# Attention values gathered with the tokens streaming, in 16 small-tile products a batch

### What is the reference?

```python
levels = running bracket level of each token, clipped to 0..31      # x: (8, 512) token ids
h  = level_emb[levels] * 0.15                                       # (8, 512, 256)
qkv = layernorm(h) @ w_attn                                         # 16 heads of 16
wei = softmax(causal(q @ k.T * 16 ** -0.5));  y = wei @ v           # per head
h  = h + y @ w_proj
h  = h + bit_linear(silu(depthwise_conv(bit_linear(layernorm(h), w1))), w2)
```

### Which lines change?

The roles of the two operands are swapped. The values become the weights, in blocks of 64 rows (two heads x 32 levels) by 32 columns, and 512 tokens stream: 8 products for a batch, each on a tile of its own of 64 rows by 32 columns, each row half into its own bank. Another 8 products of the same size stream the same data against `den_blk`, blocks of ones, so that each of the 128 rows has its own sum. The result stands with channels on partitions, so `turn_y` and `put_yt` are gone. VectorE now inverts 128x512 sums and multiplies 128x512, twice a batch. The rows of `w_proj` are put in the matching order on the host. In the loop the whole gather stands behind the first two score columns.

```diff
-        v_blk = sb("v_blk", [P, SC, QH * HD + QH], F32)
+        v_blk = sb("v_blk", [P, SC, QH * HD], F32)
+        den_blk = sb("den_blk", [P, QH * HD], F32)
...
-        rden = sb("rden", [P, TT, H], F32)
...
-        y_t = sb("y_t", [P, 2, 2, DC, P], F32)
+        rden = y_norm[:, 0, :, :].rearrange("p (j u) d -> p j (u d)", j=DC)
+        y_t = sb("y_t", [P, DC, T], F32)
...
-                w = QH * HD + QH
-                for c in range(SC):
-                    mm = nc.tensor.matmul(bank[4 + t % 2][:, c * w:(c + 1) * w], expo[r][:, c, t * P:(t + 1) * P],
-                                          v_blk[:, c, :], start=True, stop=True)
-                mm.then_inc(s["y_psum"], 1)
-
-            def turn_y(b, r, u):
...
+            def values(r, c, j):
+
+                rows, cols = slice(64 * j, 64 * (j + 1)), slice(32 * j, 32 * (j + 1))
+                return nc.tensor.matmul(bank[4 + j][32 * c:32 * (c + 1), :], v_blk[rows, c, cols], expo[r][rows, c, :],
+                                        start=True, stop=True)
+
+            def denominators(r, c, j, o):
+
+                rows, cols = slice(64 * j, 64 * (j + 1)), slice(32 * j, 32 * (j + 1))
+                return nc.tensor.matmul(o[32 * c:32 * (c + 1), :], den_blk[rows, cols], expo[r][rows, c, :],
+                                        start=True, stop=True)
+
+            def gather_values(b, r):
+
+                pe.wait_ge(s["weighted"], 2 * b + 1)
+                wait(pe, s["y_ready"], DC * b)
+                if b == 0:
+                    pe.wait_ge(s["half_weighted"], 1)
+                for c in range(SC):
+                    for j in range(2):
+                        values(r, c, j)
+                if b > 0:
+                    pe.wait_ge(s["h1_ready"], 2 * b)
+                    for c in range(SC):
+                        for j in range(2):
+                            mm = denominators(r, c, j, bank[6 + j])
+                    mm.then_inc(s["y_psum"], 2)
                 else:
-                    pe.wait_ge(s["y_ready"], TT * b + t - 1)
+                    pe.wait_ge(s["wscaled"], 1)
+                    for c in range(SC):
+                        mm = denominators(r, c, 0, bank[7])
+                    mm.then_inc(s["y_psum"], 1)
+                    pe.wait_ge(s["rden_ready"], 1)
+                    for c in range(SC):
+                        mm = denominators(r, c, 1, bank[7])
+                    mm.then_inc(s["y_psum"], 1)
...
             def project(b, u):
 
-                pe.wait_ge(s["yt_ready"], 2 * b + u + 1)
+                pe.wait_ge(s["y_ready"], DC * b + DC)
...
-                        mm = nc.tensor.matmul(o, y_t[:, u, t, j, :], wp[:, j, :], start=False, stop=(j == DC - 1))
+                        mm = nc.tensor.matmul(o, y_t[:, j, n:n + P], wp[:, j, :], start=False, stop=(j == DC - 1))
...
                 for half in range(2):
-                    for t in (2 * half, 2 * half + 1):
-                        if live[1]:
-                            gather_values(i + 1, 1 - par, t)
+                    if live[1] and half == 1:
+                        gather_values(i + 1, 1 - par)
...
-            def put_yt(b, u):
...
+            def normalise(b, j):
+
+                dve.wait_ge(s["y_psum"], j + 1 if b == 0 else DC * b + DC)
+                V.reciprocal(rden[:, j, :], bank[7 if b == 0 else 6 + j][:, :]).then_inc(s["rden_ready"], 1)
+                dve.wait_ge(s["rden_ready"], DC * b + j + 1)
+                wait(dve, s["h1_psum"], 2 * b)
+                V.tensor_tensor(y_t[:, j, :], bank[4 + j][:, :], rden[:, j, :], ALU.mult).then_inc(s["y_ready"], 1)
...
                 if live[1]:
-                    normalise(i + 1, 1 - par, 0)
-                    normalise(i + 1, 1 - par, 1)
+                    normalise(i + 1, 0)
                 if live[3]:
                     mark_levels(i + 3)
                 if live[1]:
-                    normalise(i + 1, 1 - par, 2)
-                    normalise(i + 1, 1 - par, 3)
+                    normalise(i + 1, 1)
```

More of the change, by code:

```diff
@@ L217, in build @@
             level_psum onehot_ready count_psum count_ready score_rows row_max_ready neg_hi_ready neg_lo_ready
-            neg_psum neg_ready score_cols exp_ready half_weighted weighted y_psum rden_ready y_ready yt_psum yt_ready h1_psum h1_ready
+            neg_psum neg_ready score_cols exp_ready half_weighted weighted y_psum rden_ready y_ready h1_psum h1_ready
             stats_ready stats_gate st_chain var_ready rstd_ready rows_gate xn_set xn_ready xn_max qs_chain up_scale lift_scale xr_ready
@@ L383, in score_cols @@
                                  start=False, stop=True).then_inc(s["score_cols"], 1)
[L385 to L393, removed]
-                else:
-                    pe.wait_ge(s["y_ready"], TT * b + t - 1)
-                w = QH * HD + QH
-                for c in range(SC):
-                    mm = nc.tensor.matmul(bank[4 + t % 2][:, c * w:(c + 1) * w], expo[r][:, c, t * P:(t + 1) * P],
-                                          v_blk[:, c, :], start=True, stop=True)
-                mm.then_inc(s["y_psum"], 1)
@@ L439, in attend @@
                     score_rows(i + 3, 1)
-                if live[1]:
-                    turn_y(i + 1, 1 - par, 0)
-                    turn_y(i + 1, 1 - par, 1)
                 for u in range(2):
@@ L483, in _ @@
             pe.wait_ge(s["v_ready"], QH + 1)
-            gather_values(0, 0, 0)
-            gather_values(0, 0, 1)
             turn_max(2)
[L487 to L491, removed]
+            gather_values(0, 0)
             pe.wait_ge(s["emb_split"], 6)
@@ L538, in turn_top @@
                 if b == 0:
-                    pe.wait_ge(s["yt_ready"], 2 * B)
+                    pe.wait_ge(s["y_ready"], DC * B)
                 for t in range(TT):
@@ L607, in feed @@
                     expand(i + 3, 2)
-            gather_values(B - 2, 0, 0)
             for c in range(SC):
                 score_cols(B - 1, c)
-            gather_values(B - 2, 0, 1)
+            gather_values(B - 2, 0)
             for c in range(4):
                 expand(0, c)
-            gather_values(B - 2, 0, 2)
-            gather_values(B - 2, 0, 3)
+            project(B - 2, 0)
             expand(0, 4)
             expand(0, 5)
-            turn_y(B - 2, 0, 0)
+            project(B - 2, 1)
             expand(0, 6)
[L621 to L624, removed]
+            gather_values(B - 1, 1)
             expand(0, 7)
-            gather_values(B - 1, 1, 1)
             expand(1, 0)
-            gather_values(B - 1, 1, 2)
             expand(1, 1)
             convolve(0)
-            gather_values(B - 1, 1, 3)
-            turn_y(B - 1, 1, 0)
             expand(1, 2)
-            turn_y(B - 1, 1, 1)
+            project(B - 1, 0)
             expand(1, 3)
             expand(1, 4)
-            project(B - 1, 0)
             turn_top(0)
@@ L685, in _ @@
                                  columns.unsqueeze(2).broadcast_to([P, QH, QH, L]), ACT.Copy).then_inc(s["picks_ready"], 1)
-            nc.scalar.activation(v_blk[:, :, QH * HD:], head4.unsqueeze(1).broadcast_to([P, SC, QH]),
-                                 ACT.Copy).then_inc(s["v_ready"], 1)
+            nc.scalar.activation(den_blk[:, :].rearrange("p (j d) -> p j d", d=HD),
+                                 head4.unsqueeze(2).broadcast_to([P, QH, HD]), ACT.Copy).then_inc(s["v_ready"], 1)
             act.wait_ge(s["xhat_tp"], 1)
@@ L776, in attend @@
                     exponent(i + 2, par, 3)
-                for u in range(2):
-                    if live[1]:
-                        put_yt(i + 1, u)
                 if live[0]:
@@ L808, in _ @@
             for u in range(2):
-                put_yt(0, u)
-            for u in range(2):
                 put_h1(0, u)
@@ L842, in silu @@
                 if b < 2:
-                    act.wait_ge(s["y_psum"], TT * (B - 1 + b))
+                    act.wait_ge(s["y_psum"], DC * (B - 1 + b))
                     act.wait_ge(s["wq_ready"], 2)
@@ L938, in _ @@
             silu(0, 0, 0)
-            put_yt(B - 2, 0)
             left_tap(0, 5)
-            put_yt(B - 2, 1)
             left_tap(0, 4)
@@ L963, in _ @@
             layer_norm(B - 2, 2)
-            put_yt(B - 1, 0)
             left_tap(1, 2)
@@ L969, in _ @@
             silu(1, 1, 0)
-            put_yt(B - 1, 1)
             middle_tap(1, 3)
@@ L1402, in _ @@
             negate_max(2)
-            for t in range(TT):
-                normalise(0, 0, t)
+            for j in range(DC):
+                normalise(0, j)
             count_group(1)
@@ L1512, in _ @@
             variance(B - 3)
-            normalise(B - 2, 0, 0)
-            normalise(B - 2, 0, 1)
+            normalise(B - 2, 0)
             left_outer(0, 0)
@@ L1518, in _ @@
             right_outer(0, 1)
-            normalise(B - 2, 0, 2)
+            normalise(B - 2, 1)
             right_outer(0, 2)
-            normalise(B - 2, 0, 3)
```

(8 more changed lines are left out.)

### Where does the old version spend its time?

The page is one execution under the profiler, slowest core; times in us unless marked ns, Lnnn a source line. Parts: engine busy times, 40 slices in busy tenths (PEclk is TensorE's granted clock), DMA queues, the critical chain, the costliest instruction groups (busy, mean ns, idle before and its releaser), DMA issues.

```text
span 257.0 us, 4255 instructions
## 1 busy us (share of the span) xinstructions
PE 238.7 (93%) x1383; PEld 151.4 (59%) x1391; DVE 219.6 (85%) x384; ACT 209.9 (82%) x362; POOL 171.6 (67%) x159
## 2 busy tenths in 40 slices
PE   7879999999999999999999787989989898998985
PEld 4633587676767676567666444554645555464863
DVE  4888889787877777575899989999999999999976
ACT  5756856777777777899999999999999999999720
POOL 3053605597988888498575977768778484886950
PEclk9999999999999999999999999999999999999999
DMA  5900000004040404001304040021200102020044
GB/s 180 380 0 3 1 0 3 1 0 84 0 82 4 83 0 82 3 1 27 57 0 82 3 83 1 0 52 33 82 1 21 65 0 82 3 82 0 18 150 163
DMA packets 22230, 12.26 MB, mean 48 GB/s; under 512 B 17232, under 2 KB 21584, under 8 KB 21952
## 3 DMA queue, kind: packets, MB, share of 16 engines
q1 hardware_dynamic: 22208, 11.99, 17.0%
HBM read 3.60 MB, written 4.19 MB: 30 GB/s over the span
## 4 chain that ended last, share of the span: by engine, by line
PE 55%; DVE 21%; ACT 12%; issue 8%; DMA 1%; SPq 1%; ACTq 0%; DVEq 0%; another core or an unknown queue 0%
PE bank L421 11%; PE bank L398 11%; DVE r L1436 10%; PE bank L518 9%; ACT hid L855 5%; PE bank L382 4%; ACT pre L831 4%; PE bank L361 3%; PE bank L570 3%; PE bank L408 3%; PE bank L381 3%; PE bank L541 2%; DVE pre L1416 2%; PE bank L419 2%; DVE pre L1426 1%
## 5 line engine op out<-in xcount | busy, mean ns | idle before, releaser
L518 PE MATMUL bank<-xs_t,w1t 128*128 128x512 f16 x256 | 60.9, 379 | 1.1 <-ACT hid L863 0.9
L1426 DVE SCALAR_TENSOR_TENSOR pre<-bank,cws,pre 128x511 f32<-128x511 f32 x56 | 39.9, 740 | 4.1 <-ACT pre L831 3.8
L831 ACT ACTIVATE pre<-bank,cb,cws 128x512 f32<-128x512 f32 x56 | 42.6, 794 | 0.8
L1127 POOL TENSOR_TENSOR pre<-pre,wa 128x511 f32<-128x511 f32 x24 | 30.0, 1273 | 19.5 <-DVE pre L1426 19.4
L518 PEld LDWEIGHTS bank<-xs_t,w1t 128*128 128x128 f16 x256 | 24.0, 98 | 30.2 <-issue 4.7
L1067 POOL TENSOR_TENSOR hid<-hid,count 128x1024 f32<-128x1024 f32 x15 | 35.1, 2358 | 7.8 <-ACT hid L720 7.8
L1436 DVE TENSOR_REDUCE r<-hid 128x512 f32<-128x4096 f32 x8 | 35.3, 4418 | 0.3 <-issue 0.3
L855 ACT ACTIVATE hid<-pre 128x1024 f32<-128x1024 f32 (+1 forms) x32 | 33.7, 1053 | 0.3 <-POOL pre L1127 0.3
L398 PEld LDWEIGHTS bank<-v_blk,hid 128*128 128x128 f32 x256 | 30.9, 192 | 3.7 <-issue 1.4
L421 PE MATMUL bank<-wp,y_t 128*128 128x256 f32 x128 | 32.0, 380 | 0.0
L398 PE MATMUL bank<-v_blk,hid 128*128 128x68 f32 x256 | 31.5, 274 | 0.2 <-DVE y_norm L1284 0.2
(11 more groups left out here) (162 smaller groups left out, 491.0 us busy)
## 6 DMA issues: line engine op xcount, KB each, us to landing
out<-h SPq DMA_DIRECT2D x7, 512.0 KB, 2.8
hid<-in_w SPq DMA_DIRECT2D x2, 1024.0 KB, 7.5
wa<-in_w_attn SPq DMA_DIRECT2D x1, 768.0 KB, 4.4
wp<-in_w_proj SPq DMA_DIRECT2D x1, 256.0 KB, 8.7
out<-h SPq DMA_DIRECT2D x1, 256.0 KB, 2.1
out<-h SPq DMA_DIRECT2D x2, 128.0 KB, 1.9
shared<-in_emb SPq DMA_DIRECT2D x1, 128.0 KB, 2.1
r<-in_ck SPq DMA_DIRECT2D x2, 64.0 KB, 2.0
```

The source lines that it names most:

```text
L518: mm = nc.tensor.matmul(bank[c % 4][:, :], w1t[:, j, c * P:(c + 1) * P], xs_t[:, b, a, :, j, :], start=(j == 0 and a == 0), stop=(j == DC ...
L831: nc.scalar.activation(pre[:, c % 4, :], bank[c % 4][:, :], ACT.Identity, bias=cb[:, c:c + 1], scale=cws[:, c, 1:2]).then_inc(tap_mid[c], 1)
L1127: nc.gpsimd.tensor_tensor(pre[:, c % 4, 1:T], pre[:, c % 4, 1:T], side[SIDE.index(c)][:, 1:T], ALU.add).then_inc(side_added[c], 1)
L1426: V.scalar_tensor_tensor(pre[:, c % 4, 0:T - 1], bank[c % 4][:, 1:T], cws[:, c, 2:3], pre[:, c % 4, 0:T - 1], ALU.mult, ALU.add).then_inc( ...
```

### What were the times without the change?

| | |
|---|---|
| time of the profiled execution | 258.75 us |
| its span | 257.0 us |
| TensorE matmul busy | 238.7 us (93%) |
| VectorE busy | 219.6 us (85%) |
| ScalarE busy | 209.9 us (82%) |
| GpSimd busy | 171.6 us (67%) |
| granted TensorE clock | 0.999 |
| L398, the gather's products, in the chain of waits | 11% |
| L421, the projection, in the chain of waits | 11% |
| L1284, normalise's multiply, 128x256 | 32 times, mean 424 ns |
| L1264, a row maximum over 128x512 | 24 times, mean 681 ns |
| L1255, the copy of the one-hot rows, 128x512 | 7 times, mean 682 ns |

### What was predicted before the run?

The prediction took a closed loop through projection, score columns, gather and normalising to bound the kernel, about 23 us a turn against 13.05. Its sum was 258.9 + 50 + 16 = 325 us; it predicted 322 us, 80% between 286 and 345.

### What happened to the run time?

The edit cost 25.1% of the run time.

The kernel takes 323.82 us (median of 4 runs, 322.82 to 324.6) against 258.87 us (median of 4, 258.81 to 258.98): a ratio of 1.2506, with a 95% interval from 1.2471 to 1.2541, or 65 us more.

What follows compares the result with a forecast made beforehand.

Steps and rivals of the forecast that it cites:

- The reciprocal's price: VectorE's normalising: a reciprocal of 512 elements at 154 ns plus 6 ns an element, an estimated 3.2 us, twice a batch.
- The way to a faster kernel that the prediction named: VectorE's reciprocal at 0.68 us and tiles fully overlapping: a turn of 11.5 us, kernel about 250 us; chance of faster 0.06.
- the prediction's own terms: One loop turn: projection to next gather 5.1 us, score columns 1.2, wait and hand-overs 1.3, gather 7, normalising 8.5.
- The closed loop: Loop turn: projection, score columns, wait for row maximum, gather and normalising end to end, about 23 us against 13.05.
- VectorE's part: Normalising before the projection: reciprocal and multiply 3.9 us twice, with a 0.68 us copy of one-hot rows between, 8.5 us.
- The gather's price: TensorE's gather: 16 float32 products, neighbours overlapping by half, some 0.43 us each, 7 us a batch.
- the case in which all tiles run at once: TensorE's gather with all tiles running at once: 2 us for the gather, the kernel near 295 us; no separate chance given.
- The clock: TensorE's projection to next gather, put at 5.1 us a turn; no fall of the clock was priced.
- The parts of the sum: Whole kernel: 10 us more in each of five turns, 50 us, plus some 16 us for first and last two batches.

### Why was the prediction right, and which of its steps was not?

**The cause.** The kernel became 65 us slower because VectorE now inverts 128x512 sums twice a batch, at 3.35 us each, between the gather and the projection, where TensorE has nothing left to do but wait. With those reciprocals replaced by copies of the same size (0.69 us each) the kernel took 279.35 us instead of 323.82. With such a reciprocal put twice a batch into the kernel before, and nothing else changed, it took 311.5 us instead of 259.3. Each of these two was executed once, and both effects are far larger than the 5.3 us by which executions of one kernel differed here at most.

**The reciprocal's price: right.** The three small reciprocals of the profile before (166 ns for 2 elements a partition, 178 for 4, 252 for 16) were put on a line of 154 ns plus 6 ns an element, which gave 3.2 us for 512; 3.35 us were measured. From 4 to 512 elements the slope is (3354 - 178) / 508 = 6.25 ns. The way to a faster kernel that the prediction named, with 250 us, priced the reciprocal like a row maximum of 512 elements, 0.68 us. It gave that case a turn of 11.5 us, but the prediction's own terms add up to 13.0 us (5.1 + 1.2 + 1.3 + 2.0 + 3.4), so no gain was to be had even there; with the reciprocals replaced by copies a turn at full clock took 13.04 us. The Trainium skill, "VectorE: DVE Perf Modes", "Walkthrough: the 8-slice pipeline in each mode", says that the reciprocal is an iterative divide with a repeat count of eight. By that rule it should cost well more than a copy; the traces agree, with 3354 ns against 687 ns for a copy of the same 128x512.

**The closed loop: right.** The prediction put the change's cost into a chain that nothing overlaps. It let the normalising of a batch, its projection, the next batch's score columns and the next gather stand end to end, at about 23 us a turn. The turn took 20.5 us, and the chain of waits runs through just these. VectorE's part, from the end of the gather to the first row maximum, had been put at 8.5 us and took 8.6.

**The gather's price: the step that failed.** The prediction had the second half of a float32 product wait for the first on its tile, and the next tile start only behind it, some 0.43 us a product and 7 us a batch for the 16 products. They took 1.96 us: eight products, where one of full size takes 0.86 us by itself, finish in 1.02 us on eight tiles, and the other eight in 0.94 us. When the same products were made to share two tiles, they took 7.0 us and the kernel 370.96 us. The prediction named the case in which all tiles run at once, with 2 us for the gather, but did not expect it, and it gave that case near 295 us. That case is what happened, and the kernel took 29 us more. The Trainium skill, "TensorE: Matmul & The Clock Gate", "Measured speedup vs the span model", puts a pack of products at the length of one plus about 4 ns for each further tile. By that rule, with this case's 0.86 us, 8 tiles would be an estimated 0.89 us. The trace comes close, with 1.02 and 0.94 us.

**The clock: left out of the sum.** The prediction priced the projection, all the way to the next gather, at the 5.1 us that it took before, at full clock. But VectorE's two reciprocals leave TensorE idle for 3.6 us twice a turn, and the granted clock falls to 0.50. The projection's first half then takes 1.71 us a quarter instead of 0.86. With TensorE kept busy in those gaps, a turn took 18.38 us instead of 20.54 and the kernel 316.29 us (median of 4 executions, 312.56 to 317.9). This miss and the one on the gather have opposite signs: 5.0 us too much and 2.2 us too little in a turn, or some 25 and 11 us in the five.

**The parts of the sum.** Of the 66 us that were added in the prediction, 50 were for the five turns and 16 for the first and the last batches. Measured between the gathers' starts it is 39.7 us and 24.2 us. The first batch's gather alone began 3.2 us later, since it now stands behind the turning of the maxima, and its projection ran for its first half at the low clock. So the total is right, and its parts are off by 10 and by 8 us, with opposite signs. That 322 us came so close to 323.8 is luck; that the kernel would lose tens of microseconds to the two reciprocals on a closed path is not.

**What stays open.** With the reciprocals replaced by copies there are still 20 us to the kernel before: 8.5 us ahead of the loop's first gather, 7.9 us in the five turns, 4.1 us behind them. In the loop the clock fell in three of five turns; at full clock a turn took 13.04 us, as before the change. How much of the rest is the clock's isn't settled. With the copies and a few products put into TensorE's remaining gaps the kernel took 273.31 us, but the five turns took 71.9 us against 72.4, and 3.9 of the 6.0 us were gained before the first of those products ran: there the same instructions met a clock that fell some 5 us later. The waits of the first and the last batches weren't traced one by one.

### What carries over to other kernels?

Count what a change of layout does to the number of elements that each partition must handle, and price that with the instruction's cost an element, not with its cost at the old size: the old reciprocals were 16 elements wide and looked cheap at 252 ns. Here three small widths in the same profile gave 3.2 us for 512 elements, where 3.35 us were measured. An engine that waits for microseconds can also pay twice: here the work behind a wait of 3.6 us ran at half the clock. A total that comes out right doesn't show that its terms are; and where an experiment's total lands in its range, look at whether the gain lies where the edit acts.

### What did the runs show of the hardware?

Eight float32 products of 64 rows by 32 columns with 512 columns streaming finish in 0.94 to 1.02 us on eight tiles and in 3.46 to 3.55 us on two, where one such product of full size takes 0.86 us. That the halves of a float32 product do not hold up the products on other tiles was not expected.

The same instructions with the same waits met either level of the clock. In the kernel with copies in place of reciprocals TensorE stood idle for 0.90 us and then for 1.31 or 1.32 us in each of the five turns; the granted clock stayed at 1.00 in the first two (13.04 us each) and averaged 0.79, 0.88 and 0.89 in the other three (15.94, 14.67 and, in the loop's last turn, 15.75 us).
